# Another spread of the score products, the maxima's transposition and the list writes over the slots of an attention loop

## The edit

The scores of the next image are spread as 2, 1, 2, 1, 2, 1, 2, 1 over slots 0 to 7, where they were 1, 1, 1, 1, 2, 1, 3, 2. The transposition of the maxima goes from slot 9 to slot 10; in a slot "maxima" jobs come first, so that it stands ahead of "shift", which stays in slot 10. The seven list writes of a group, which stood together in slot 9 of the last step, go one each to slots 0, 2, 4, 5, 7, 9 and 11 of that step; only the first waits for the places.

```diff
-S_IN_SLOT = [1, 1, 1, 1, 2, 1, 3, 2, 0, 0, 0, 0]
+S_IN_SLOT = [2, 1, 2, 1, 2, 1, 2, 1, 0, 0, 0, 0]
...
-ROUTE = ((2, "hot", 5), (2, "route", 8), (2, "place", 9), (3, "list", 9))
-MAXIMA = (("negmax", 9), ("trM", 9), ("shift", 10))
+LIST_SLOTS = (0, 2, 4, 5, 7, 9, 11)
+ROUTE = ((2, "hot", 5, 0), (2, "route", 8, 0), (2, "place", 9, 0)) + tuple(
+    (3, "list", slot, t) for t, slot in enumerate(LIST_SLOTS))
+MAXIMA = (("negmax", 9), ("trM", 10), ("shift", 10))
...
-        parts["route"] = [(slot, job, 0) for s, job, slot in ROUTE if s == step]
+        parts["route"] = [(slot, job, arg) for s, job, slot, arg in ROUTE if s == step]
...
-                def list_tokens(bd, i):
+                def list_tokens(bd, i, t):
                     group, par, _ = bd.finished(i, "route")
-                    pool.wait_ge(placed, group + 1)
-                    settle(pool)
-                    for t in range(NT):
-                        pool.indirect_dma_start(
-                            out=list_d, out_offset=bass.IndirectOffsetOnAxis(
-                                ap=place_i[:, par, t:t + 1].bitcast(U32), axis=0),
-                            in_=tok_now[:, par, t:t + 1], in_offset=None, bounds_check=LIST - 1,
-                            oob_is_err=False).then_inc(listed[par], 16)
+                    if t == 0:
+                        pool.wait_ge(placed, group + 1)
+                        settle(pool)
+                    pool.indirect_dma_start(
+                        out=list_d, out_offset=bass.IndirectOffsetOnAxis(
+                            ap=place_i[:, par, t:t + 1].bitcast(U32), axis=0),
+                        in_=tok_now[:, par, t:t + 1], in_offset=None, bounds_check=LIST - 1,
+                        oob_is_err=False).then_inc(listed[par], 16)
...
-                            list_tokens(bd, i)
+                            list_tokens(bd, i, arg)
```

## The computation

```python
# 64 images -> 196 patch tokens of 192 values each; 12 heads of 16; 4 experts, one per token
h = patchify(x) @ W.T + b
def attn(z):
    q, k, v = heads(z @ wq.T + bq) * HEAD_DIM ** -0.5, heads(z @ wk.T + bk), heads(z @ wv.T + bv)
    q, k = p_rope(q), p_rope(k)
    a = softmax(einsum('bqd,bkd->bqk', q, k))
    return merge(einsum('bqk,bkd->bqd', a, v)) @ wo.T + bo
h = h + attn(layernorm(h))
def ffn(z):
    top = argmax(z @ Wg + bg)              # one of 4 experts for each token
    y = gelu(z @ W1[e] + b1[e]) @ W2[e] + b2[e]   # only e = top counts
    return y
h = h + ffn(layernorm(h))
```

## The kernel as it stood

| | |
|---|---|
| median of 3 runs | 2097.23 us (2091.2 to 2097.32) |
| profiled execution | 2101.58 us, its span 2099.8 us |
| granted TensorE clock, mean | 0.892 |
| busy, share of the span | TensorE 88%, VectorE 57%, GpSimd 48%, ScalarE 40% |
| attention phase | about 28 of the page's 40 equal slices, some 1,470 us; the experts take the rest |
| in attention, from 600 to 1400 us | TensorE 90.0%, VectorE 65.7%, ScalarE 49.8%, GpSimd 47.5% busy |

### Its profile

How to read it: one execution, slowest core, us unless ns; L and a number is a source line. 1 busy time by engine, 2 the same in 40 slices (tenths; PEclk the granted TensorE clock), 3 DMA queues, 4 the chain that set the end, 5 groups by cost and what they waited for, 6 DMA issues and landing times. The chain is left out here.

```text
span 2099.8 us, 49855 instructions
## 1 busy us (share of the span) xinstructions
PE 1844.6 (88%) x14276; PEld 1534.4 (73%) x14277; DVE 1186.6 (57%) x3728; ACT 848.5 (40%) x1918; POOL 1014.8 (48%) x1555
## 2 busy tenths in 40 slices
PE   5689899898999999889999988888728999999997
PEld 4467677676767677666767766666517999999997
DVE  2256665856666665766666585776643444443442
ACT  1255454545444454545445454555411222222221
POOL 4353455444444444454444444555024565656664
PEclk8699898988888898998979799999758999999999
DMA  4533333334233233343232334323201111111111
GB/s 124 139 99 87 96 80 86 99 106 117 75 97 80 85 81 98 104 113 96 81 85 82 86 105 124 98 54 110 65 20 33 40 41 40 41 37 40 38 40 29
DMA packets 116986, 165.44 MB, mean 79 GB/s; under 512 B 39243, under 2 KB 92471, under 8 KB 110387
## 3 DMA queue, kind: packets, MB, share of 16 engines
q1 hardware_dynamic: 100242, 142.26, 24.5%
q0 software_dynamic: 13440, 19.84, 3.4%
q10 hardware_dynamic: 3072, 0.61, 0.2%
HBM read 113.50 MB, written 48.92 MB: 77 GB/s over the span
## 5 line engine op out<-in xcount | busy, mean ns | idle before, releaser
L969 DVE TENSOR_REDUCE nmax<-s_bank 98x2 f32<-98x392 f32 x768 | 418.4, 564 | 238.1 <-PE s_bank L643 217.5
L831 ACT ACTIVATE prob<-st_bank 98x392 f32<-98x392 f32 x768 | 372.3, 494 | 376.1 <-PE st_bank L661 357.1
L643 PE MATMUL s_bank<-kst,qst 96*98 96x196 bf16 x1536 | 268.7, 269 | 102.5 <-DVE nmax L969 63.1
L643 PEld LDWEIGHTS s_bank<-kst,qst 96*98 96x98 bf16 x1536 | 164.7, 131 | 217.1 <-DVE nmax L969 110.1
L661 PE MATMUL st_bank<-qst,kst 98*98 98x196 bf16 x1536 | 282.6, 269 | 31.7 <-DMA qst<-nT 22.1
L1331 PE MATMUL h_bank<-xnT,w_now 97*128 97x128 f32 (+1 forms) x2448 | 292.6, 276 | 1.5 <-ACT xnT L1368 1.5
L1331 PEld LDWEIGHTS h_bank<-xnT,w_now 97*128 97x128 f32 (+1 forms) x2448 | 288.6, 192 | 2.4 <-ACT xnT L1368 2.2
L1376 ACT ACTIVATE hT<-h_bank 128x768 f32<-128x768 f32 x102 | 82.7, 810 | 388.7 <-PE h_bank L1331 384.9
L1092 POOL TENSOR_TENSOR qkT<-qkT,part 96x448 f32<-96x448 f32 x112 | 116.7, 1042 | 232.7 <-ACT part L738 232.4
L661 PEld LDWEIGHTS st_bank<-qst,kst 98*98 98x98 bf16 x1536 | 173.6, 135 | 72.4 <-issue 29.1
L1340 PE MATMUL y_bank<-x_sb,hT 128*128 x1224 | 217.4, 328 | 1.7 <-DVE y L1447 1.1
(11 more groups left out here) (116 smaller groups left out, 2826.3 us busy)
## 6 DMA issues: line engine op xcount, KB each, us to landing
x_sb<-xT_dram SPq DMA_DIRECT2D x112, 336.0 KB, 3.3
parts<-part SPq DMA_DIRECT2D x192, 147.0 KB, 2.9
qst<-parts SPq DMA_DIRECT2D x192, 147.0 KB, 3.1
kst<-parts SPq DMA_DIRECT2D x192, 147.0 KB, 3.1
token_rows<-h SPq DMA_DIRECT2D x16, 594.1 KB, 5.1
w_sb<-w_dram SPq DMA_DIRECT2D x1, 2304.0 KB
x_sb<-w_dram SPq DMA_DIRECT2D x1, 2304.0 KB
qst<-nT ACTq DMA_DIRECT2D x128, 4.6 KB
```

Of the source, the lines that this page charges most:

```text
L643: mm = pe.matmul(s_bank[hd % S_BANKS][0:QC, k * TOK:(k + 1) * TOK], qst[0:SK, f, s, a + k * QC:a + (k + 1) * QC], kst[0:SK, f, s, a:a + TO ...
L831: act.activation(prob[:, prob_of(i, slot), :, :], st_bank[slot % 2][0:QC, 0:2 * TOK].rearrange("p (k t) -> p k t", k=2), ACT.Exp, scale=fl ...
L969: dve.tensor_reduce(nmax[:, :, stack_of(hd)], s_bank[hd % S_BANKS][0:QC, 0:2 * TOK].rearrange("p (k t) -> p k t", k=2), AX.X, ALU.max, neg ...
```

## On the chip

Run time went up by 2.9%.

The changed kernel took 2155.0 us (2154.27 to 2168.97), the kernel before 2097.28 us beside it: ratio 1.0289, 95% interval 1.0235 to 1.0343, slower by 58 us. The profiled execution took 2155.47 us, its span 2153.7 us, the mean granted clock 0.898 (0.892 before).

A forecast was written before the change was run, and what follows sets the result against it. The prediction took TensorE, about 90% busy, to set the attention phase's pace. Gains of 99 us less 33 us given back made 66 us less, 2031 us; likeliest 2025 us, range 1975 to 2070.

The forecast's parts named there:

- the score products' wait for the maxima: Attention phase, TensorE: three quarters of the 36.0 us wait for nmax would go, 27 x 1.84 = 50 us saved.
- Fewer pauses would leave fewer half-clock stretches: TensorE's granted clock: fewer pauses, fewer stretches at half clock, 20 us saved by estimate; one stretch costs about 2 us.
- the four microseconds with TensorE 3.35 us busy: Placed in slots 4 to 7: VectorE 3.62 us busy of 4, TensorE 3.35, granted clock 0.50 right behind.
- The transposition of the maxima one slot later: TensorE's transposition would find nparts made a slot later, its 11.3 us wait gone: 11 x 1.84 = 20 us saved.
- the later start of the DMA that stores the maxima as rows of q (shift): Shift DMA starts about 0.5 us later; its wait of 6.1 us may triple, 12 x 1.84 = 22 us given back.
- The spread list writes: List writes held back GpSimd's subtraction, so ScalarE and TensorE waited; spread out they give 5.0 x 1.84 = 9 us.
- The wait of TensorE for the stacked k of the next group: Stacking of the next group has less time; its wait of 11.9 us may grow by half, 11 us given back.
- a slower outcome: 2107 us if shift and stacking waits take all the score waits release and new pauses add some 10 us; slower 0.05.

## Review

### Why the prediction was wrong

The prediction had the kernel faster, 2025 us in a range of 1975 to 2070 us; it took 2155.0 us, 58 us more than before.

The main cause is a pause that the new spread of the scores makes. TensorE forms q and k of the next group's tokens in slot 6 and transposes them ("trQ") in slot 9; between the two, ScalarE copies and GpSimd rotates them, ready 4.36 us after the start of the product before the change and 4.39 us after it, in a case of each. The spread takes short waits and 0.79 us of TensorE's own work out of this stretch, but the rotation is ready no sooner. Where TensorE had paused for 0.49 and 0.64 us, it now stood still for 1.6 us at trQ, twice in each group of four images, and behind 22 of 28 such pauses its granted clock was 0.50, half. With trQ one slot later and all else as changed, the kernel took 2059.1 us, 96 us less than the change; the same move in the kernel before left its time as it was (2097.89 us).

In what follows a step is the work between one splitting of the maxima and the next, four to a group, named 0 to 3 by the step of the loop in which it ends; idle time is TensorE's, and clock loss is its busy time times (1 - granted clock). Waits are us in 800 us of the attention phase.

Point by point:

- Three quarters of the score products' wait for the maxima would go, a gain of 50 us. This is the step that failed. The wait fell from 36.0 to 23.1 us, not to 9; 8.1 of what is left are four waits in step 0, where VectorE starts its reductions late and the profile shows no reason. And what it released was not a gain: the prediction took this wait in slots 6 and 7 for the bound of that stretch and did not follow the job that is next in TensorE's order there, trQ, back to its own chain, where a wait of 27.5 us now stands. The Trainium skill says in "TensorE: Matmul & The Clock Gate", section "Step-by-step: what each phase is for", that matmuls stay in program order and only weight loads are pulled ahead. The trace agrees: no matmul of the later jobs ran in the pause of 1.61 us.
- Fewer pauses would leave fewer half-clock stretches, 20 us. This was wrong in sign for steps 1 and 2. Idle time hardly moved there (2.12 to 2.38, 2.39 to 2.24 us), but the clock loss rose from 1.02 to 2.36 and from 0.51 to 2.88 us: much the same idle time, most of it in one piece, went with more time at the lower clock. Idle time and clock loss together rose by 3.8 us a group in these two steps and not at all in steps 0 and 3. The prediction also misplaced its own evidence: the four microseconds with TensorE 3.35 us busy, right ahead of the half clock, are not slots 4 to 7 but slots 8 to 10, and the wait inside them is that of slot 9 for the split maxima (nparts):

```profile
1029.19 0.26 PE L621 MATMUL work<-identb,nparts 98*24 98x98 bf16 x2 [0.65 <-DVE nparts L979]
```

- The transposition of the maxima one slot later would save 20 us, and the later start of the DMA that stores the maxima as rows of q (shift) cost 22. With this move alone the kernel took 2103.5 us, a ratio of 1.0025 with an interval that holds 1. The wait for the split maxima (nparts), 11.3 us, did vanish; 7.8 us turned up at trQ and 6.3 us more at that DMA. In the whole change the shift wait fell, from 6.1 to 3.0 us; why was not tested.
- The spread list writes would save 9 us. Alone they took 63 us off (2037.1 us, ratio 0.9714), seven times as much. The wait that the prediction named did go: seven writes in a row had held GpSimd from 1004.30 to 1013.04 us in the case that it read. But idle time stayed as it was (2.27 and 2.30 us a step), and nearly all of the gain is clock loss (2.61 to 1.68 us a step), not the 5.0 us of wait that the sum was built on. This gain hid more than half of what the rest of the change cost on top of it, 118 us.
- The wait of TensorE for the stacked k of the next group would grow by half, 11 us. It grew from 11.9 to 40.1 us. In a case of each kernel the stacking took 17.6 and 16.7 us from its first issue to the first scores of step 3 that need it, so a TensorE that comes sooner waits longer. In the kernel before TensorE spent much of that stretch at the lower clock (clock loss 7.98 us in step 3) and came nearly in time; after the change the clock loss is 3.72 us and the idle time 6.75 us after 2.50. The two cancel, so this wait did not cause the slowdown: with trQ one slot later it doubled to 79.8 us and the kernel was 96 us faster. It limits what is to be gained, though: trQ one slot later in the kernel before raised it to 36.8 us, and what the clock gave back (2.61 to 2.17 us a step) went into idle time.

What the prediction said of a slower outcome named the right ingredients, new pauses and half clock, but gave 10 us for them and the shift wait as a partner that did not grow.

What stays open: with the spread of the scores alone the kernel took 2182.8 us, and its step 0 was 3.35 us longer than before. About 1 us of that is work moved over from step 3, and 1.4 us a group are waits for VectorE's late start, whose cause the profile does not name; with the list writes spread as well, step 0 took 1.9 us less (24.53 us), and how they act on it was not taken apart. Nor is it shown why the spread list writes lower the clock loss while idle time stays. That the lower clock follows from the pause, and not from something that comes with it, is shown only in so far as both went together when trQ was moved. With the maxima's transposition put back ahead of trQ, which cuts the pause in two (0.96 and 0.40 us), the clock did not come back (clock loss 2.80 us a step), so the length of the single pause alone does not settle it.

### What to carry to other kernels

Before a wait is booked as a gain, look at the next instruction in that engine's order that depends on another engine, and time its chain from its own start: what is freed ahead of it is worth only what lies above that chain. Count the change of granted clock beside idle time, step by step. Here idle time and clock loss together gave 57 us where 58 were measured, but 117 us where 96 were measured for trQ one slot later: such a sum over the middle steps says where the time goes, and its last microseconds are luck. When a change has several parts, time each alone: here a gain of 63 us and a loss of 118 us on top of it were hidden in one number, and one consumer moved a slot later was worth 96 us.

### What the runs showed of the hardware

Pauses of 1.6 us at one instruction were followed by granted clock 0.50 in 22 of 28 cases, for six microseconds in the case shown. Take all pauses of TensorE from 300 to 1500 us that began at full clock, and ask whether the clock was at its lower level within 5 us of their end. For those of 1.3 us and more it was in 34 of 44 cases in the changed kernel and in 5 of 11 in the kernel before; for those of 0.4 to 0.6 us in 3 of 25 and 20 of 71. It is a tendency, not a rule. And nearly the same busy time and idle time (3.36 and 3.12 us a step) went with a clock of 0.89 in one kernel and 0.95 in the other, worth 96 us of 2155.

Seven indirect DMA writes in a row kept GpSimd from all else for 8.7 us (1004.30 to 1013.04 in the kernel before), 0.94 to 1.08 us each and 0.30 us between two:

```profile
1004.30 1.05 POOL L1114 DMA_INDIRECT expert_lists<-tok_now,place_i  x1 [0.49 <-issue]
1005.65 1.08 POOL L1114 DMA_INDIRECT expert_lists<-tok_now,place_i  x1 [0.30 <-issue]
...
1013.07 1.04 POOL L1092 TENSOR_TENSOR qkT<-qkT,part 96x448 f32<-96x448 f32 x1
```
